# Another order of the matmuls of a score unit, and output sums of all eight pairs in every second step

**Profiler page.** The page is one execution under the profiler, slowest core; times in us unless marked ns, Lnnn a source line. Parts: engine busy times, 40 slices in busy tenths (PEclk is TensorE's granted clock), DMA queues, the critical chain, the costliest instruction groups (busy, mean ns, idle before and its releaser), DMA issues. The chain is left out here.

```text
span 1213.6 us, 46999 instructions
## 1 busy us (share of the span) xinstructions
PE 1077.0 (89%) x19757; PEld 804.0 (66%) x19757; DVE 1031.2 (85%) x1690; ACT 932.7 (77%) x1283; POOL 799.6 (66%) x699
## 2 busy tenths in 40 slices
PE   1379999999999999999999999999967889989788
PEld 0256777777777777777777777777745756666567
DVE  5589999999999999999999999999858588888673
ACT  2579999989989899899898998989824466666454
POOL 3758988888888888888888888888324112212131
PEclk9889999999999999999999999999979899999989
DMA  6011211112112111111111211211000011111001
GB/s 234 18 36 41 49 39 46 46 38 52 40 41 52 37 48 44 39 49 42 46 46 38 50 42 40 53 37 46 12 3 4 24 37 46 30 32 49 4 18 53
DMA packets 38712, 51.63 MB, mean 43 GB/s; under 512 B 12326, under 2 KB 19656, under 8 KB 38248
## 3 DMA queue, kind: packets, MB, share of 16 engines
q1 hardware_dynamic: 35528, 44.70, 14.1%
q10 hardware_dynamic: 2976, 3.94, 1.0%
HBM read 6.64 MB, written 2.10 MB: 7 GB/s over the span
## 5 line engine op out<-in xcount | busy, mean ns | idle before, releaser
L927 DVE TENSOR_TENSOR ah_pt_lo<-ah_turned,ah_pt_hi 128x1024 f16<-128x1024 f32 x256 | 312.2, 1220 | 37.6 <-ACT ah_pt_hi L745 37.5
L920 DVE TENSOR_REDUCE ah_neg_max<-ah_scores 128x2 bf16<-128x1024 f32 x256 | 310.9, 1214 | 0.0
L738 ACT ACTIVATE ah_turned<-ah_turned 128x1024 f32<-128x1024 f32 x256 | 261.1, 1020 | 25.4 <-PE ah_turned L617 25.4
L745 ACT ACTIVATE ah_pt_hi<-ah_turned 128x1024 f16<-128x1024 f32 x256 | 262.2, 1024 | 8.2
L659 PE MATMUL ah_pv<-ah_v_hi,ah_pt_hi 128*128 128x65 f16 x2048 | 213.9, 195 | 1.2 <-DVE ah_heads_out L935 1.0
L660 PE MATMUL ah_pv<-ah_v_lo,ah_pt_hi 128*128 128x64 f16 x2048 | 212.0, 192 | 0.0
L661 PE MATMUL ah_pv<-ah_v_hi,ah_pt_lo 128*128 128x65 f16 x2048 | 210.9, 193 | 0.0
L659 PEld LDWEIGHTS ah_pv<-ah_v_hi,ah_pt_hi 128*128 128x128 f16 x2048 | 184.7, 97 | 21.7 <-issue 1.3
L528 POOL TENSOR_TENSOR ah_sin_part<-ah_sin_part,aw_sin 128x512 f32<-128x512 f32 x126 | 160.0, 1270 | 54.7 <-DMA ah_sin_part<-ah_qk_full 54.2
L660 PEld LDWEIGHTS ah_pv<-ah_v_lo,ah_pt_hi 128*128 128x128 f16 x2048 | 187.6, 98 | 0.7
L661 PEld LDWEIGHTS ah_pv<-ah_v_hi,ah_pt_lo 128*128 128x128 f16 x2048 | 187.7, 97 | 0.0
(11 more groups left out here) (251 smaller groups left out, 2487.3 us busy)
## 6 DMA issues: line engine op xcount, KB each, us to landing
ah_sin_part<-ah_qk_full SPq DMA_DIRECT2D x512, 64.0 KB, 2.1
b_k_stack<-b_k_hi SPq DMA_DIRECT2D x64, 32.0 KB, 1.9
out_x<-m_x_all SPq DMA_DIRECT2D x8, 256.0 KB, 2.0
m_x_all<-in_x ACTq DMA_DIRECT2D x1, 1792.0 KB, 9.0
b_q_stack<-b_q_hi ACTq DMA_DIRECT2D x56, 32.0 KB, 2.0
p_w_raw<-in_w_a SPq DMA_DIRECT2D x1, 1344.0 KB, 11.2
b_k_stack<-b_k_lo SPq DMA_DIRECT2D x32, 32.0 KB, 2.1
b_q_stack<-b_q_lo SPq DMA_DIRECT2D x32, 32.0 KB, 2.0
```

The costliest lines, as they stand in the source:

```text
L738: act.activation(turned[:, u % 2, :, :, :], turned[:, u % 2, :, :, :], ACT.Exp).then_inc(exp_ready, 1)
L745: act.activation(pt_hi[:, u, :, :, :], turned[:, u % 2, :, :, :], ACT.Copy).then_inc(pt_hi_ready, 1)
L920: dve.tensor_reduce(neg_max[:, u, :], scores[:], AX.X, ALU.max, negate=True).then_inc(max_ready, 1)
L927: dve.tensor_tensor(pt_lo[:, u, :, :, :], turned[:, u % 2, :, :, :], pt_hi[:, u, :, :, :], ALU.subtract).then_inc(pt_split, 1)
```

**Starting point.**

| what | before |
| --- | --- |
| median of 3 runs | 1213.72 us |
| profiled execution, its own time / span of its trace | 1215.4 us / 1213.6 us |
| busy over the span: TensorE, VectorE, ScalarE, GpSimd | 1077.0, 1031.2, 932.7, 799.6 us |
| busy from 400 to 500 us: TensorE, VectorE, ScalarE, GpSimd | 96.54, 92.58, 90.65, 84.88 us |
| granted TensorE clock there | 1.00 |
| one step: key projection at 400.03 us, the next at 412.76 us | 12.73 us |

**Task.**

```python
q, k, v = jnp.split(x @ w_qkv.T, 3, axis=-1)      # to heads: (b, 16, 512, 64)
q = q * cos + rotate_half(q) * sin + fenc
k = k * cos + rotate_half(k) * sin + fenc
attn = jax.nn.softmax(jnp.einsum('bhid,bhjd->bhij', q, k) * scale, axis=-1)
out = jnp.einsum('bhij,bhjd->bhid', attn, v)
out = out.transpose(0, 2, 1, 3).reshape(b, n, INNER)
x = x + out @ w_out.T + b_out
```

**Modification.** In each unit TensorE's order was: shift of the other rows, scores of a later unit, shift of own rows, three products. It becomes: shift of own rows, three products, scores of a later unit, shift of the other rows. The last shift now reports the turned scores as ready; a semaphore from the products stands ahead of it. The output sums take all eight pairs of a finished batch for one tile of tokens in every second step; the last batch has its first four pairs summed in steps 61 and 63 and the rest in step 64. For that the buffer `ot` is doubled, and the waits for `x_added` count the sums that there are.

```diff
-        ot = s.sb("ot", [P, A_PAIRS, SEQ], F32)
+        ot = s.sb("ot", [P, 2, A_PAIRS, SEQ], F32)
...
-        def output_tiles(g):
-
-            return range(TPB) if g.at(STEPS) else [g.residue % 4]
+        def output_sum(n):
+
+            pairs, half = range(A_PAIRS), A_PAIRS // 2
+            if n == STEPS:
+                return BATCH - 1, range(TPB), pairs[half:]
+            if n in (STEPS - 3, STEPS - 1):
+                first = 0 if n == STEPS - 3 else TPB // 2
+                return BATCH - 1, range(first, first + TPB // 2), pairs[:half]
+            if n >= A_PAIRS and n % 2 == 0:
+                return n // A_PAIRS - 1, [n % A_PAIRS // 2], pairs
+            return None
+
+        def sums_until(n):
+
+            return sum(output_sum(m) is not None for m in range(n + 1))
...
-                elif g.first(7):
+                elif output_sum(n - 3) is None:
                     pe.wait_ge(ot_copied, n - 3)
                 else:
-                    pe.wait_ge(x_added, n - 6)
+                    pe.wait_ge(x_added, sums_until(n - 3))
                 project(g, Q, proj_ready["q"])
...
                 if own:
-                    pe.wait_ge(shift_begun, n + 1)
-                else:
...
                     pe.wait_ge(max_ready, n + 1)
                     if not (g.first() and u < 2):
                         pe.wait_ge(pt_split, n - 1)
+                else:
+                    pe.wait_ge(products_ready, n + 1)
...
-                                     unit[rows, rows].unsqueeze(1).to_broadcast([half, TPB, half]), start=not own,
-                                     stop=False, skip_group_check=True)
+                                     unit[rows, rows].unsqueeze(1).to_broadcast([half, TPB, half]), start=own,
+                                     stop=not own, skip_group_check=True)
                 if not own:
-                    done.then_inc(shift_begun, 1)
+                    done.then_inc(turned_ready, 1)
...
                 if g.there():
-                    shift(g, u, False)
+                    shift(g, u, True)
+                    turned_products(g, u)
                 to = g if u < 2 else g.ahead(1)
                 if to.there():
                     score(to, (u + 2) % 4)
                 if g.there():
-                    shift(g, u, True)
-                    turned_score(g, u)
+                    shift(g, u, False)
...
+                batch, tiles, pairs = output_sum(g.number)
                 pe.wait_ge(ot_copied, g.number)
-                first = g.ahead(-4 - g.residue % 4).residue
-                pairs = range(first, first + 4)
-                for t in output_tiles(g):
+                for t in tiles:
                     tok = slice(t * P, (t + 1) * P)
                     for a in pairs:
-                        done = pe.matmul(side[:, tok], ot[:, a, tok], wo[:, a, :], start=(a == pairs[0]),
+                        done = pe.matmul(side[:, tok], ot[:, batch % 2, a, tok], wo[:, a, :], start=(a == pairs[0]),
                                          stop=(a == pairs[-1]))
...
                 by_heads(g, 3)
-                if not g.first(4):
+                if output_sum(g.number) is not None:
                     project_out(g)
```

More of the change, by code:

```diff
@@ L460, in first_attention @@
         max_ready = s.sem("max_ready")
-        shift_begun = s.sem("shift_begun")
+        products_ready = s.sem("products_ready")
         turned_ready = s.sem("turned_ready")
@@ L491, in at @@
                 return isinstance(self.number, int) and self.number == n
-            def sums(self):
-                return self.number - 4
             def par(self):
@@ L574, in project_v @@
                 else:
-                    pe.wait_ge(x_added, g.ahead(-2).sums() + 1)
+                    pe.wait_ge(x_added, sums_until(g.number - 2))
                 a = g.residue
@@ L601, in shift, with turned_products @@
                     done = pe.matmul(turned[:, u % 2, h, :, rows], neg_max[rows, u, h:h + 1].to_broadcast([half, P]),
-                                     unit[rows, rows].unsqueeze(1).to_broadcast([half, TPB, half]), start=not own,
-                                     stop=False, skip_group_check=True)
+                                     unit[rows, rows].unsqueeze(1).to_broadcast([half, TPB, half]), start=own,
+                                     stop=not own, skip_group_check=True)
                 if not own:
-                    done.then_inc(shift_begun, 1)
-            def turned_score(g, u):
+                    done.then_inc(turned_ready, 1)
+            def turned_products(g, u):
                 par = g.par()
@@ L612, in turned_score @@
                 q = slice(u * P, (u + 1) * P)
-                for i, (of_k, of_q) in enumerate(((rot_hi, rot_hi), (rot_hi, rot_lo), (rot_lo, rot_hi))):
+                for of_k, of_q in ((rot_hi, rot_hi), (rot_hi, rot_lo), (rot_lo, rot_hi)):
                     for j in range(TPB):
@@ L617, in turned_score @@
                             done = pe.matmul(turned[:, u % 2, h, j, :], of_k[rows, par, 1, j * P:(j + 1) * P],
-                                             of_q[rows, par, 0, q], start=False, stop=(i == 2 and j == TPB - 1),
-                                             skip_group_check=True)
-                done.then_inc(turned_ready, 1)
+                                             of_q[rows, par, 0, q], start=False, stop=False, skip_group_check=True)
+                done.then_inc(products_ready, 1)
             def score(g, u):
@@ L670, in turn_out @@
                 else:
-                    pe.wait_ge(x_added, g.sums() + 1)
+                    pe.wait_ge(x_added, sums_until(p))
                 for t in range(TPB):
@@ L777, in copy_out @@
                 act.wait_ge(proj_ready["ot"], g.number + 1)
-                act.activation(ot[:, g.residue, :], side[:], ACT.Copy).then_inc(ot_copied, 1)
+                act.activation(ot[:, g.batch % 2, g.residue, :], side[:], ACT.Copy).then_inc(ot_copied, 1)
             def step(g):
@@ L940, in add_out @@
             def add_out(g):
+                batch, tiles, _ = output_sum(g.number)
                 dve.wait_ge(prep.bias_added, BLOCKS)
-                dve.wait_ge(sum_ready, g.sums() + 1)
-                tiles = output_tiles(g)
-                of = g.ahead(-4).batch * TPB
+                dve.wait_ge(sum_ready, sums_until(g.number))
+                of = batch * TPB
                 x = x_all[:, of + tiles[0]:of + tiles[-1] + 1, :].rearrange("p t c -> p (t c)")
```

**Outcome.** New time over old: 0.9749, so faster.

The changed kernel takes 1184.08 us (median of 4 runs, 1181.07 to 1185.34) against 1213.71 us (4 runs beside them): ratio of the means 0.9749, 95% interval 0.9727 to 0.9771; the medians are 29.6 us apart. The forecast was 1190 us in a range of 1178 to 1207.

A forecast was written before the change was run, and what follows sets the result against it. VectorE was taken as the bound: two steps of 2 x 11.88 - 0.28 + 1.2 = 24.7 us instead of 25.46, 0.38 us a step, 24 us over 64 steps, giving 1190 us, range 1178 to 1207.

The forecast's parts named there:

- The gap on TensorE: First attention, between shift and scores: the 24 products fill TensorE's wait for the maxima, 0.61 us a step.
- VectorE's gap: First attention: turned scores complete some 0.3 us earlier, which eats VectorE's 0.55 us a step of waiting for the exponentials' copy.
- VectorE as the bound: First attention's steady steps: VectorE sets the time after the change, two steps taking 24.7 us instead of 25.46.
- 2 x 11.88 us of VectorE's own work: Two steps of 12.73 us, each less 0.85 us of VectorE's waits (0.55 for the exponentials' copy, 0.30 for the query projection).
- one addition of 0.28 us: Output sums: whole sums of eight pairs halve VectorE's additions, saving 0.28 us in two steps.
- 1.2 us of idle time behind the doubled sum: Every second step: projection of 2.0 us instead of 1.0 us in each leaves VectorE idle an estimated 1.2 us.
- the 0.30 us that VectorE waited for the query: First attention: VectorE's wait for the query projection, 0.30 us a step, taken off its 12.73 us step.
- The way to slower: Doubled projection stalls VectorE and ScalarE 1.0 us each even step, odd steps win nothing: 1246 us; chance of slower 0.09.

**Why the prediction was right.**

**The main cause** is the place of the products. Before, TensorE stood still for 0.2 to 0.3 us in three of the four units of a step (a unit is the work on 128 queries), between the first shift and the scores, because the scores have one buffer and must wait until VectorE has read the maxima of the ones before; the 24 products, which need no new maximum, came behind that wait and were held up with it, and so were ScalarE's exponentials and VectorE's low halves. With the order of the matmuls changed alone the kernel took 1186.21 us against 1215.43 us, 29.2 us of the 32.3 us that the whole change won on that chip. With the scores put ahead of the products it took 1237.91 us and with the scores behind everything 1200.49 us: 37.4 us for the place of the scores alone. Both of these lie above the changed kernel's 1184.08 us; in both, the last shift stands right behind the products that it waits for.

**The gap on TensorE.** The forecast said that the products would fill the scores' wait for the maxima, 0.61 us a step. Right for the most part: that wait fell from 14.5 us in 300 us to 2.3 us, and two of the four units became 0.27 and 0.20 us shorter, 0.47 us a step. The unit ahead of the output sum won 0.18 us in odd steps only; in even ones the scores still wait 0.18 us there, and the sum behind them waits for ScalarE's copy of the turned output.

The Trainium skill, Perfetto Trace Analysis, Optimization Strategy, says that a gap which repeats over a stretch on the engine that should be saturated can mean too few buffers in memory. The trace agrees, with 47 waits in 300 us on the scores' one buffer; here the gap was filled by another order, without a second buffer, which no run tried.

**VectorE's gap.** The forecast said that its 0.55 us a step of waiting for the exponentials' high halves would go, because the turned scores are complete earlier. The mechanism was right. Before, ScalarE in its turn waited for the turned scores once in a step, from 300 to 600 us:

```profile
ACT ah_turned L738 <- PE ah_turned L617: 8.6, 24, 0.4
```

With the sums alone changed this wait was 8.7 us; with the order alone and with both parts it is not in the list, and VectorE's wait behind it fell from 13.3 us to 0.4 us with both. It did not go whole. Before, the low halves started 1.77 us behind the maxima ahead of them (405.66 to 407.43 us), where 1.14 us is usual: 0.63 us late. After, they start 1.32 us behind them in each step (402.45 to 403.77 us), 0.18 us late, right behind ScalarE's copy of the high halves, which ends at 402.71 + 1.02 = 403.73 us. Such a rest is too short for the list.

**VectorE as the bound, and what the doubled sum gives back.** The forecast summed two steps as 2 x 11.88 us of VectorE's own work, less one addition of 0.28 us, plus 1.2 us of idle time behind the doubled sum: 24.7 us. Measured were 24.40 us, so the sum came out close, but in part by errors that cancel. The term that was mis-sized is the 1.2 us, for which no working was given: VectorE waits 0.31 us for the sum and 0.36 us for the values behind it, 0.67 us in all, and not for the query. That takes 0.53 us from the sum, to 24.17 us. The late starts, 0.18 us in each of two steps, which the forecast put at nothing, bring it to 24.53 us. The 0.13 us left fit VectorE's own work, which was put too high: its wait for the high halves before was 0.63 us from start to start and not 0.55 us, 0.08 us in each step. That VectorE bounds the steps without a sum is seen where the scores come behind everything: TensorE's last shift then waits 0.24 us for the products in every unit (22.8 us in 96 waits over 300 us), and these steps take 11.62 us as in the changed kernel. The 1190 us were some 6 us too high. The 0.30 us in two steps are 10 us over 64 steps; at the end of the attention 1.8 us go the other way (the last three intervals between ScalarE's copies of the turned output take 31.14 us, before 29.33 us), and the rest is not accounted for.

**The sums.** By the forecast's own terms the doubled sum was a loss: 1.2 us of new idle time in two steps, against 0.28 us for an addition and twice the 0.30 us that VectorE waited for the query. It is a small gain. The intervals between ScalarE's copies give the length of a step by what is summed in it (the first steps of the attention have none; the old order with eight pairs is the kernel with the sums alone changed, the new one with four pairs the kernel with the order alone):

| step | old order | new order |
| --- | --- | --- |
| without a sum | 12.08 us | 11.62 us |
| sum of four pairs | 12.73 us | 12.28 us |
| sum of eight pairs | 13.32 us | 12.78 us |

The order wins 0.45 to 0.54 us in every kind of step. A sum of eight pairs costs 1.24 us in the old order, where two of four cost 1.30 us, and 1.16 us in the new one, where two of four cost 1.32 us. With the sums changed alone the kernel took 1214.6 us, a ratio of 0.9995 (0.9985 to 1.0005), and TensorE waited longer for the maxima (21.5 us in 300 us, not 14.5). On top of the new order they win 3.0 us: two steps of the order alone take 24.57 us, with the sums 24.40 us. In the order-alone kernel VectorE still waits 9.2 us in 300 us for the query's projection and TensorE 8.1 us for the addition; with the sums both are gone, and 8.1 us of new waits of VectorE stand in their place (3.8 and 4.3 us). At the end of the attention, where the sums of the last batch crowd into three of its last four steps, the last three intervals are 31.14 us, with the order alone 28.45 us.

**The other side.** The way to slower was that even steps lose 1.0 us and odd ones win nothing back. Against the order alone (12.28 us) the even step loses 0.50 us (12.78 us) and the odd one wins 0.66 us (11.62 us). Against the kernel before the even step stayed as long as it was (12.78 us against 12.73), since the order paid for its longer sum, and the odd one became 1.11 us shorter.

**What to carry to other kernels.**

When an engine takes its work in order, look at what stands behind a wait without needing what is waited for, and put it ahead: here that was worth 2.3% without an instruction less. Where three engines are each above 90% busy, price the change by the engine that will be the densest afterwards, with the stalls that the change adds on it; and a saving on an engine that still waits elsewhere can turn into a longer wait there, as with the sums alone. Between a matmul and the one that waits for its result, leave other matmuls: here 0.22 us of them were enough.

**What the runs showed of the hardware.**

A matmul that waits for a semaphore of the matmuls just before it starts late. With the scores behind everything, the last shift stands right behind the products and began 0.46 us after their last group (401.63 to 402.09 us) instead of the 0.22 us at which groups follow one another. The last two products of that group and the shift that waits for them:

```profile
401.80 0.22 PE L626 MATMUL ah_turned<-ah_rot_hi,ah_rot_lo 64*128 64x128 f16 x2
402.09 0.28 PE L610 MATMUL ah_turned<-ah_unit,ah_neg_max 64*128 64x256 bf16 x2
```

The 0.24 us, 4 times in each of 64 steps, are 61 us of TensorE. That kernel, in which the scores start later too, lost 17 us in time (1200.49 us against 1183.17 us), all of it in the even steps: these take 13.37 us instead of 12.78 us, while odd ones take 11.62 us in both. With the scores between, 0.22 us of work, the shift starts on time (409.35, 409.58 and 409.81 us in the changed kernel); only its weight loads still wait for the products (11.3 us in 62 waits over 300 us).

The Trainium skill, TensorE: Matmul & The Clock Gate, Single matmul latency, gives a bf16 matmul alone with 128 rows of contraction (398 + N) / 2.4 ns at the full clock, 219 ns for N = 128 columns. The trace is in line with it, but is no test of it: the products have 64 rows, and their ends, and so their 0.22 us, are modelled in the profile. What the trace shows is that the shift starts 0.29 us after the last products start (401.80 to 402.09 us).
